# Eight-layer sequence model on eight cores: output weights permuted by their loads, float32r scores for the first maxima, a series sum moved, and the quantised stage by halves

## The chip, the cores and the metric

The kernel runs on the 8 NeuronCores of one Trainium2 chip. Each core computes one of the eight sequences of the batch with its own copy of all weights; the cores exchange nothing. The time is the device time of the slowest core in microseconds (us), a median over runs. On a core, TensorE (PE in the rows, its weight loads PEld), VectorE (DVE), ScalarE (ACT) and GpSimd (POOL) work beside each other and wait for one another through semaphores; SyncE (SP) issues the DMAs. The granted clock in the rows is that of TensorE: 1.00 is 2.4 GHz, 0.50 is 1.2 GHz.

## The reference, cut to what matters

The input x (128 tokens by 128 features per sequence) passes through four attentions and four feed-forward parts, each on a layer norm of x and added to x:

```
x = x + L0_xattn(ln(x), ctx)      # 16 heads of 8, softmax(q k) v, out @ out_w.T + out_b
x = x + L0_ffn(ln(x))             # gelu branch, 8 experts top-2, three rotations expm(gens[i]), gate
x = x + L1_xattn(ln(x), ctx)      # per head a temperature from statistics of the scores, by a small MLP
x = x + L1_ffn(ln(x))             # 8 experts, silu gate
x = x + L2_xattn(ln(x), ctx)      # causal
x = x + L2_ffn(ln(x))             # quantised: below
x = x + L3_xattn(ln(x), ctx)      # linear attention
x = x + L3_ffn(ln(x))             # 8 experts, gelu
```

The quantised part rounds activations per token and weights to -1, 0, 1:

```
_act_quant(x):    scale = 127 / max|x|;  round(x * scale) clipped to -128..127, / scale
_bitlinear(x, w): _act_quant(x) @ _weight_quant(w).T
out = _bitlinear(silu(_bitlinear(x, w_gate)) * _bitlinear(x, w_up), w_down)
```

## The kernel before

Everything of a core's sequence stays on the chip: one 128x128 tile of x, eight banks of PSUM (`bank`), and weights that arrive by some 25 DMAs, all issued by SP in one fixed order (`sp` block): x, the context, the first query and key weights (`load_params(0)`), the first value weights, the generators, biases, `load_params(1)`, small constants, `load_params(2)` and `(3)`, then the experts of the first and second expert stage, `load_params(4)` (quantised weights), `(5)`, and the experts of the last stage. The program of each engine is written out by hand in the order in which it runs; semaphores link them. `keep_clock(n)` are n products of ones by ones that nobody reads; they only keep TensorE at work while it waits.

**The attentions** (`attention(K)`, K = 0, 1, 2 for the first three). Heads are handled in four groups r of four heads s. Scores come twice: `scores(r)` gives them with queries on the partitions, one 512-wide product per group, from which VectorE takes each row's maximum (L832, or L882 for K = 1); `scores_turned` gives them with keys on the partitions, 16 products of 128x128, onto which `less_maxima(r)` (L1271) adds minus the maxima, and whose exponentials (`Ex`, L586) go into `values(r)` (L1284: values `Vz`, sums `Oz`). `Km` holds the keys once per head position s, masked, so that four heads can share a product. For K = 0 and 1 `scores` uses float32 (`qT`, `Km`), for K = 2 already float32r copies (`qTr`, `Kmr`). Between them for K = 0 stand products of the generators' power series (L1424), whose pieces make the rotations.

**The output weights.** `values` leaves the 128 rows of a head output in the order s, r, d (tile s, group r, feature d), while the rows of the weights `wo` stand in the order r, s, d. So `output_weights(K)` (L1397) multiplies the weights by a permuted identity, `ident_by_tile` (made by VectorE, L807), and ScalarE copies the result from PSUM to `wo_by_tile` (L494): for K = 0 behind `less_maxima(3)`, for K = 1 and 2 in the pauses of the temperature MLP of the second attention, with one copy for both, ahead of the exponential `tinv` (L557). The product L1388 uses `wo_by_tile`.

**The layer norms** (`layer_norm(n)` on VectorE): mean and variance, then GpSimd raises variance plus epsilon to -1/2 (L380). For n = 1, ahead of the first expert stage, VectorE copies x (`residual(0)`, L850), centres and scales (L755), and only then adds the last piece of the power series (`series_sum`, L776); TensorE turns the normed x (L1214), then three blocks of the series (L1474), then the router's product follows (L1479), as soon as VectorE has scaled the turned x (L942).

**The quantised stage** (`bit_ffn`), a chain between the engines: centre (L745), largest magnitude (L1109), round (L1111, L1112), turn (L1567), two products for gate and up (L1571, L1572), `keep_clock(14)`; ScalarE makes the silu of the gate by two halves (L675), VectorE multiplies by up (L1126), takes the largest magnitude (L1128), the inverse (L1102), rounds by two halves (L1130, then L1134 to bfloat16), TensorE turns four blocks (L1576), VectorE clips and copies all four at once (L1137), `keep_clock(2)`, four accumulating products (L1583) and the sum onto x (L1140). The weights are quantised by `weight_quant` on VectorE: gate and up (0, 1) in the third attention, down (2) behind `residual(2)` in `bit_ffn`.

## Time and profile before

| | before |
|---|---|
| time, median of 3 runs | 126.27 us (126.23 to 126.68) |
| profiled execution, its own time | 126.18 us |
| its span (first to last instruction, slowest core) | 124.4 us, cores 123.3 to 124.4 |
| busy: PE, DVE, ACT, POOL | 115.9, 72.1, 60.3, 26.0 us |
| chain of waits, share of the span | PE 70%, DVE 16%, ACT 7%, issue 4%, POOL 1% |
| DMA | 14.11 MB, busy up to 47 us, little after |

A profile is of one execution. Busy PE includes the `keep_clock` products (24.6 us), so it does not say how much of PE's work matters; that is read from the chain of waits, which follows the end of the program back through whatever was late, and from the timelines of single stages.

### The profile page before, as it was taken

The numbers are of one execution on the slowest core, as the hardware profiler recorded it, in microseconds if no ns is written. First come the engines' busy times: TensorE is split into PE (matmuls) and PEld (weight loads), VectorE is DVE, ScalarE is ACT, GpSimd is POOL, SyncE is SP. The second block draws the span as 40 slices with busy tenths as digits, with TensorE's granted clock in tenths as the row PEclk, the third lists the DMA queues.
The fourth block names the chain that finished last, engine by engine and source line by source line (L and its number), as shares of the span: only waits on it lengthen the run. The fifth ranks groups of instructions, "written<-read, shape, count | busy, mean of one in ns | idle before, by whom it ended". The sixth has DMA issues, their size and how long they took to land.

```text
span 124.4 us, 2848 instructions; the slowest of 8 cores (123.3 to 124.4 us)
## 1 busy us (share of the span) xinstructions
PE 115.9 (93%) x1083; PEld 102.6 (82%) x1083; DVE 72.1 (58%) x259; ACT 60.3 (48%) x179; POOL 26.0 (21%) x53
## 2 busy tenths in 40 slices
PE   6999997999999999999999989969899898999992
PEld 6968985999998798887799946757889787899991
DVE  1227376533658688366289866768955876331141
ACT  4013822775437899890176450821500344486550
POOL 4156926283003000100950022001001003000000
PEclk9999999999999999869999999999999999999999
DMA  2799998999999995100000000000000000000000
GB/s 50 150 252 302 248 329 285 305 329 290 333 335 336 325 296 241 71 5 0 0 5 0 3 0 3 5 0 0 0 5 0 0 0 0 5 0 3 0 0 24
DMA packets 3616, 14.11 MB, mean 113 GB/s; under 512 B 529, under 2 KB 1298, under 8 KB 2962
## 3 DMA queue, kind: packets, MB, share of 16 engines
q1 hardware_dynamic: 3602, 13.93, 35.9%
q8 instruction: 8, 0.13, 0.5%
q14 instruction: 6, 0.05, 0.1%
HBM read 13.87 MB, written 0.07 MB: 112 GB/s over the span
## 4 chain that ended last, share of the span: by engine, by line
PE 70%; DVE 16%; ACT 7%; issue 4%; POOL 1%; POOLq 0%; DVEq 0%
PE bank L1497 15%; PE bank L1514 11%; PE bank L1410 8%; PE bank L1284 5%; ACT hs L540 5%; PE bank L1424 4%; PE bank L1259 3%; PE bank L1251 2%; PE bank L1335 2%; DVE rinv L841 2%; PE bank L1219 1%; PE bank L1271 1%; PE bank L1388 1%; PE bank L1214 1%; PE bank L1397 1%
## 5 line engine op out<-in xcount | busy, mean ns | idle before, releaser
L1410 PE MATMUL bank<-ones 128*128 128x128 f32 x164 | 24.6, 298 | 1.1 <-POOL ones L386 1.1
L1410 PEld LDWEIGHTS bank<-ones 128*128 128x128 f32 x164 | 22.7, 213 | 1.2 <-POOL ones L386 1.1
L1497 PE MATMUL bank<-xnT,moe 128*128 128x128 f32 x160 | 21.8, 278 | 0.3 <-DVE xnT L751 0.3
L1497 PEld LDWEIGHTS bank<-xnT,moe 128*128 128x128 f32 x160 | 19.5, 192 | 0.7 <-DVE xnT L751 0.7
L637 ACT ACTIVATE hs<-bank,moe 128x128 f32<-128x128 f32 x48 | 13.9, 366 | 8.5 <-PE bank L1497 8.5
L1514 PE MATMUL bank<-moe,hs 128*128 128x128 f32 x120 | 16.6, 277 | 0.3 <-DVE hs L1026 0.3
L1514 PEld LDWEIGHTS bank<-moe,hs 128*128 128x128 f32 x120 | 14.8, 192 | 0.7 <-DVE acc L982 0.4
L380 POOL TENSOR_TENSOR rstd<-veps,neghalf 128x1 f32<-128x1 f32 x7 | 3.9, 557 | 42.4 <-DVE veps L738 42.4
L982 DVE SCALAR_TENSOR_TENSOR acc<-bank,wgt,acc 128x128 f32<-128x128 f32 x16 | 5.6, 349 | 10.2 <-PE bank L1514 10.1
L494 ACT ACTIVATE early<-bank 128x384 f32<-128x384 f32 (+1 forms) x9 | 4.1, 466 | 5.5 <-PE bank L1424 2.4
L1424 PE MATMUL bank<-early 128*128 128x128 f32 x48 | 6.7, 283 | 0.0
L1424 PEld LDWEIGHTS bank<-early 128*128 128x128 f32 x48 | 5.8, 191 | 1.0 <-issue 1.0
L841 DVE RECIPROCAL rinv<-bank 128x128 f32<-128x128 f32 x3 | 2.9, 958 | 5.6 <-PE bank L1284 5.6
L1284 PE MATMUL bank<-Ex,Vz 128*32 128x128 f32 x96 | 5.9, 296 | 0.2 <-ACT Ex L586 0.2
L832 DVE TENSOR_REDUCE negmb<-bank 128x4 bf16<-128x512 f32 x8 | 5.0, 684 | 1.7 <-PE bank L1251 1.7
L586 ACT ACTIVATE Ex<-bank 128x512 f32<-128x512 f32 x8 | 4.3, 598 | 3.3 <-PE bank L1271 3.3
L1259 PEld LDWEIGHTS bank<-qT,Km 32*128 32x128 f32 x96 | 5.0, 186 | 1.0 <-issue 0.7
L540 ACT ACTIVATE hs<-bank,negF 128x128 f32<-128x128 f32 x16 | 5.6, 404 | 0.4 <-DVE negF L882 0.4
L1259 PE MATMUL bank<-qT,Km 32*128 32x128 f32 x96 | 5.7, 279 | 0.0
L633 ACT ACTIVATE hg<-bank 128x256 f32<-128x256 f32 x8 | 3.1, 384 | 5.4 <-PE bank L1497 5.4
L1284 PE MATMUL bank<-Ex,Oz 128*32 128x128 f32 x96 | 5.6, 285 | 0.0
L494 ACT ACTIVATE xnT<-bank 128x128 f32<-128x128 f32 x3 | 0.8, 277 | 9.5 <-PE bank L1214 9.5
(318 smaller groups left out, 220.4 us busy)
## 6 DMA issues: line engine op xcount, KB each, us to landing
moe<-moe_in SPq DMA_DIRECT2D x4, 1028.0 KB, 22.5
moe<-moe_in SPq DMA_DIRECT2D x4, 768.0 KB, 20.8
moe<-moe_in SPq DMA_DIRECT2D x4, 514.0 KB, 13.2
params<-params_in SPq DMA_DIRECT2D x1, 1100.0 KB, 27.1
params<-params_in SPq DMA_DIRECT2D x1, 802.0 KB, 8.8
params<-params_in SPq DMA_DIRECT2D x1, 768.0 KB, 25.4
params<-params_in SPq DMA_DIRECT2D x1, 455.0 KB, 6.7
early<-gens_in SPq DMA_DIRECT2D x1, 384.0 KB, 4.7
```

Source lines behind the costliest of these rows:

```text
L494: copy = lambda dst, src: nc.scalar.activation(dst, src, ACT.Copy)
L540: last = nc.scalar.activation(Ein[:, T * h:T * (h + 1)], bank[S_BANKS[1][r]][:, T * (h % HG):T * (h % HG + 1)], ACT.Exp, bias=negF[:, h:h ...
L637: last = nc.scalar.activation(hs[:, e % RING, 128 * c:128 * (c + 1)], src[:, 128 * c:128 * (c + 1)], ACT.Gelu, bias=expert(m, e)[:, bias_a ...
L832: nc.vector.tensor_reduce(negmb[:, K // 2, HG * r:HG * (r + 1)], bank[S_BANKS[K][r]][:].rearrange("p (s t) -> p s t", s=HG), AX.X, ALU.max ...
L841: link(nc.vector.reciprocal(rinv[:], sums_at(K)))
L982: nc.vector.scalar_tensor_tensor(into, down_at(m, e), w, x[:] if e == 0 else before, ALU.mult, ALU.add).then_inc(acc_done[m], 1)
L1259: mm(bank[ST_BANKS[K][r]][:, cols], Km[rr, cols], qT[rr, K // 2], start=K < 2 and s == 0, stop=True, skip_group_check=True)
L1284: return mm(dst[tile], left, Ex[:, T * h:T * (h + 1)], start=first, stop=True, skip_group_check=True)
L1410: mm(bank[ps][:, 0:128], ones[:], ones[:], start=True, stop=True)
L1424: last = mm(bank[ps + a][:, 128 * k:128 * k + 128], left[:, 1 - a, k, :], right[:, a, k, :], start=True, stop=True)
L1497: last = mm(up_at(m, e)[:, cols], expert(m, e)[:, cols], xnT[:, n], start=True, stop=True)
L1514: last = mm(down_at(m, e), left, right, start=c == 0, stop=c == CHUNKS[m] - 1)
```

## The change

Four edits.

1. **Output weights by their loads.** `output_weights`, `ident_by_tile` and both copies of ScalarE go. `load_output_weights(K)` issues four DMAs for each K, one per tile s, that read the rows of `wo` from memory in the order in which the values leave them: 32 rows of 512 bytes each, 16 KB. Those of K = 0 stand ahead of `load_params(2)`, those of K = 1 and 2 ahead of `load_params(4)`.
2. **float32r scores for the first maxima.** For K = 0 too, `scores` uses `qTr` and `Kmr`. ScalarE writes `qTr` ahead of `qT`, VectorE `Kmr` ahead of `Km`; the turned scores still use the float32 copies, with a wait of their own behind the product of the generators.
3. **The last series sum ahead of the centring** in the layer norm of the first expert stage, and TensorE turns the series' blocks ahead of the normed x.
4. **The quantised stage by halves.** The down weights are quantised in the third attention, with the others. `xn` is written ahead of `veps`. The gate product signals by itself. ScalarE rounds the second half of `hr` while VectorE rounds the first. The turned blocks go to two banks (2 and 5), each pair is clipped and multiplied as soon as it is there; `keep_clock(14)` becomes 12, `keep_clock(2)` goes.

The diff, cut to its core:

```diff
+            def load_output_weights(K):
+                lo = PARAM_AT[f"l{K}_wo"][0]
+                by_tile = params_in[:, lo:lo + D].rearrange("(r s d) n -> s r d n", r=GR, s=HG)
+                for s in range(HG):
+                    sp.dma_start(wo_by_tile[TILE * s:TILE * (s + 1), K], by_tile[s]).then_inc(wo_loaded[K], 16)
...
             sp.dma_start(consts[:, 0:masks], consts_in[:, 0:masks]).then_inc(consts_loaded, 16)
+            load_output_weights(0)
             load_params(2)
...
             load_experts(1)
+            load_output_weights(1)
+            load_output_weights(2)
             load_params(4)
...
-                    act.wait_ge(wo_ps, 3)
-                    copy(wo_by_tile[:, 1:3], bank[1][:, 0:2 * D].rearrange("p (k n) -> p k n", k=2)).then_inc(wo_ready, 1)
...
+                        nc.scalar.activation(qTr[:], src, ACT.Identity, bias=par("l0_bq")).then_inc(q_ready, 1)
                         nc.scalar.activation(qT[:, 0], src, ACT.Identity, bias=par("l0_bq")).then_inc(q_ready, 1)
...
-                        act.wait_ge(wo_ps, 1)
-                        copy(wo_by_tile[:, 0], bank[5][:, 0:D]).then_inc(wo_ready, 1)
...
+                act.wait_ge(scale_ready, 1)
+                nc.scalar.activation(hr[:, HALVES[1]], hh[:, HALVES[1]], ACT.Identity, bias=magic[:],
+                                     scale=hsc[:, 2:3]).then_inc(hr_other, 1)
...
+                if n == 5:
+                    nc.vector.tensor_scalar(xn[:, n], src, mv[:, n, 0:1], None, ALU.subtract).then_inc(xn_ready, 1)
+                    nc.vector.tensor_scalar(veps[:, n:n + 1], mv[:, n, 1:2], EPS, None, ALU.add).then_inc(veps_ready, 1)
+                    return
...
                     residual(0)
+                    series_sum()
...
-                    weight_quant(0, 1)
+                    weight_quant(0, 1, 2)
...
-                nc.vector.scalar_tensor_tensor(Km[:].rearrange("p (s t) -> p s t", s=HG),
-                                               bank[3][:, 0:128].unsqueeze(1).broadcast_to([D, HG, T]), par("l0_bk"), mask,
-                                               ALU.add, ALU.mult).then_inc(km_ready, 1)
+                for masked in (Kmr, Km):
+                    nc.vector.scalar_tensor_tensor(masked[:].rearrange("p (s t) -> p s t", s=HG),
+                                                   bank[3][:, 0:128].unsqueeze(1).broadcast_to([D, HG, T]), par("l0_bk"), mask,
+                                                   ALU.add, ALU.mult).then_inc(km_ready, 1)
...
-                weight_quant(2)
                 dve.wait_ge(asc_ready, 2)
+                dve.wait_ge(gu_ps, 2)
...
-                rounded = [signal(nc.vector.tensor_scalar(hr[:, c], hh[:, c], hsc[:, 2:3], MAGIC, ALU.mult, ALU.add))
-                           for c in HALVES]
+                nc.vector.tensor_scalar(hr[:, HALVES[0]], hh[:, HALVES[0]], hsc[:, 2:3], MAGIC, ALU.mult, ALU.add).then_inc(hr_ready, 1)
+                nc.vector.tensor_scalar(hsc[:, 4:5], hsc[:, 1:2], wsc[:, 0, 2:3], None, ALU.mult)
                 for i, c in enumerate(HALVES):
-                    dve.wait_ge(dchain, rounded[i])
+                    dve.wait_ge(hr_ready, 1) if i == 0 else dve.wait_ge(hr_other, 1)
...
-                dve.wait_ge(hqT_ps, 1)
-                nc.vector.tensor_scalar(hqT[:], bank[2][:].bitcast(bf16)[:, 0:512], -128.0, None, ALU.max).then_inc(hqT_ready, 1)
+                for i, c in enumerate(HALVES):
+                    dve.wait_ge(hqT_ps, i + 1)
+                    nc.vector.tensor_scalar(hqT[:, c], bank[HQT_BANKS[i]][:].bitcast(bf16)[:, 0:256], -128.0, None,
+                                            ALU.max).then_inc(hqT_ready, 1)
...
+                    pe.wait_ge(q_ready, 2)
+                    pe.wait_ge(km_ready, 2)
                     scores_turned(0, 1)
...
+                if m == 0:
+                    pe.wait_ge(pw_summed, 1)
+                    for i in range(3):
+                        last = nc.tensor.transpose(bank[7][:, 128 * i:128 * (i + 1)], pw[:, 0, i, :], ident)
+                    last.then_inc(pw_turned, 1)
                 turn_norm(n)
...
-                mm(bank[0][:], xqT[:], wq[:, 0, :], start=True, stop=True)
+                mm(bank[0][:], xqT[:], wq[:, 0, :], start=True, stop=True).then_inc(gu_ps, 1)
                 mm(bank[1][:], xqT[:], wq[:, 1, :], start=True, stop=True).then_inc(gu_ps, 1)
-                keep_clock(14)
+                keep_clock(12)
```

Below, rows of an engine's program in its order: line, operation, what it writes and reads, shape, and how often it stands there. First TensorE in the first attention, from the scores for the maxima to the first values. Before:

```order
L1251 MATMUL bank<-Km,qT 128x512 x4
L1424 MATMUL bank<-early 128x128 x3
L1259 MATMUL bank<-qT,Km 128x128 x8
L1349 MATMUL bank<-ident,early 128x128 x3
L1271 MATMUL bank<-identb,negmb 128x128 x8
L1259 MATMUL bank<-qT,Km 128x128 x8
L1271 MATMUL bank<-identb,negmb 128x128 x8
L1397 MATMUL bank<-params,ident_by_tile 128x128
L1284 MATMUL bank<-Ex,Vz 32x128 x4
```

And after:

```order
L1270 MATMUL bank<-Kmr,qTr 128x512 x4
L1437 MATMUL bank<-early 128x128 x3
L1278 MATMUL bank<-qT,Km 128x128 x8
L1368 MATMUL bank<-ident,early 128x128 x3
L1290 MATMUL bank<-identb,negmb 128x128 x8
L1278 MATMUL bank<-qT,Km 128x128 x8
L1290 MATMUL bank<-identb,negmb 128x128 x8
L1303 MATMUL bank<-Ex,Vz 32x128 x4
```

The four wide products read the other copies, and the weights' product ahead of the values is gone. Second, TensorE in the temperature MLP of the second attention (`F`, `tmlp`: statistics and layers of the MLP). Before:

```order
L1323 MATMUL bank<-F,w1f 64x16
L1397 MATMUL bank<-params,ident_by_tile 128x128
L1326 MATMUL bank<-tmlp,params 64x16
L1397 MATMUL bank<-params,ident_by_tile 128x128
L1328 MATMUL bank<-params,ones 128x16
L1330 MATMUL bank<-tmlp,params 128x16
L1335 MATMUL bank<-wr,early 128x128 x4
```

And after:

```order
L1342 MATMUL bank<-F,w1f 64x16
L1344 MATMUL bank<-tmlp,params 64x16
L1345 MATMUL bank<-params,ones 128x16
L1347 MATMUL bank<-tmlp,params 128x16
L1352 MATMUL bank<-wr,early 128x128 x4
```

Only the small products of the MLP are left in its pauses. Third, VectorE in the quantised stage, from the copy of x to the sum onto x (`early` is the memory in which `hh`, `hr` and the scaled weights lie). Before:

```order
L850 COPY x<-bank 128x128
L1093 TENSOR_SCALAR early<-early 128x512
L1097 TENSOR_SCALAR wq<-early 128x512
L1126 SCALAR_TENSOR_TENSOR early<-bank,asc,early 128x256 x2
L1128 TENSOR_REDUCE hsc<-early 128x1
L1101 TENSOR_SCALAR hsc<-hsc 128x1
L1102 RECIPROCAL hsc<-hsc 128x1
L1130 TENSOR_SCALAR early<-early,hsc 128x256 x2
L1134 TENSOR_SCALAR hq<-early 128x256 x2
L1135 TENSOR_SCALAR hsc<-hsc,wsc 128x1
L1137 TENSOR_SCALAR hqT<-bank 128x512
L1140 SCALAR_TENSOR_TENSOR x<-bank,hsc,x 128x128
```

And after:

```order
L863 COPY x<-bank 128x128
L1144 SCALAR_TENSOR_TENSOR early<-bank,asc,early 128x256 x2
L1146 TENSOR_REDUCE hsc<-early 128x1
L1114 TENSOR_SCALAR hsc<-hsc 128x1
L1115 RECIPROCAL hsc<-hsc 128x1
L1148 TENSOR_SCALAR early<-early,hsc 128x256
L1149 TENSOR_SCALAR hsc<-hsc,wsc 128x1
L1152 TENSOR_SCALAR hq<-early 128x256 x2
L1155 TENSOR_SCALAR hqT<-bank 128x256 x2
L1159 SCALAR_TENSOR_TENSOR x<-bank,hsc,x 128x128
```

The weights' two steps left this place, one of the two rounding halves went to ScalarE, and the clip became two.

## Rows read from the trace of the kernel before

**Rows 1.** Span and mean granted TensorE clock of two of the cores.

```profile
core 0: 124.4 us, clock 0.986
core 1: 124.1 us, clock 1.000
```

**Rows 2.** Chain of waits, core 0, first attention: start us, us, engine, tile, line.

```profile
8.23 1.14 PE bank L1251 x8
...
13.90 0.28 PE bank L1397 x2
14.17 1.88 PE bank L1284 x64
...
18.65 0.24 PE bank L1388 x2
```

**Rows 3.** Timeline, third attention, float32r scores: start us, us, engine, line, operation, tiles.

```profile
75.72 0.51 PE L1251 MATMUL bank<-Kmr,qTr 32*128 32x512 f32 x4
```

**Rows 4.** Timeline, first attention: masked keys, queries, the four maxima.

```profile
7.33 0.75 DVE L862 SCALAR_TENSOR_TENSOR Km<-bank,params,mask 128x512 f32<-128x512 f32 x1 [2.52 <-PE bank L1229]
...
7.55 0.37 ACT L575 ACTIVATE qT<-bank,params 128x128 f32<-128x128 f32 x1 [1.75 <-PE bank L1234]
...
9.36 2.48 DVE L832 TENSOR_REDUCE negmb<-bank 128x4 bf16<-128x512 f32 x4 [1.28 <-PE bank L1251]
```

**Rows 5.** Timeline, SP's issues of two loads.

```profile
4.37 0.91 SPq L332 DMA_DIRECT2D params<-params_in  x2
```

**Rows 6.** DMA issues, a small load: KB each, us from issue to landing.

```profile
consts<-consts_in SPq DMA_DIRECT2D x1, 12.0 KB, 5.6
```

**Rows 7.** Timeline, second layer norm: series sum, scaling, router.

```profile
20.63 0.55 DVE L776 SCALAR_TENSOR_TENSOR early<-bank,early 128x384 f32<-128x384 f32 x1
...
21.14 0.41 DVE L942 TENSOR_SCALAR xnT<-bank,gammac,params 128x128 f32<-128x128 f32 x1
...
21.62 0.37 PE L1479 MATMUL bank<-params,xnT 128*128 128x8 f32 x2
```

**Rows 8.** Timeline, ScalarE behind the temperature MLP.

```profile
52.33 0.38 ACT L494 ACTIVATE wo_by_tile<-bank 128x256 f32<-128x256 f32 x1
52.61 0.30 ACT L557 ACTIVATE tinv<-logt,log_gain 128x16 f32<-128x16 f32 x1
```

**Rows 9.** Chain of waits, core 0, from the MLP to the output product.

```profile
49.78 0.29 PE bank L1323 x2
...
51.77 2.01 PE bank L1335 x8
...
58.37 1.12 PE bank L1410 x10
```

**Rows 10.** Chain of waits, core 1, the same places.

```profile
49.57 0.29 PE bank L1323 x2
...
58.03 1.12 PE bank L1410 x10
```

**Rows 11.** Windows, core 0: stretch; us; busy PE, PEld, DVE, ACT, POOL; granted clock; DMA, GB/s.

```profile
52.00:52.50 0.50, 0.50 (x3) 0.50 (x3) 0.00 (x0) 0.49 (x2) 0.00 (x0) 0.50 0.00 0
```

**Rows 12.** Timeline, quantised stage, VectorE.

```profile
81.25 0.96 DVE L841 RECIPROCAL rinv<-bank 128x128 f32<-128x128 f32 x1 [1.17 <-PE bank L1284]
...
83.66 0.15 DVE L738 TENSOR_SCALAR veps<-mv 128x1 f32<-128x1 f32 x1
...
89.28 0.61 DVE L1130 TENSOR_SCALAR early<-early,hsc 128x256 f32<-128x256 f32 x2
89.81 0.49 DVE L1134 TENSOR_SCALAR hq<-early 128x256 bf16<-128x256 f32 x2
...
90.75 0.42 DVE L1137 TENSOR_SCALAR hqT<-bank 128x512 bf16<-128x512 bf16 x1 [0.33 <-PE bank L1576]
```

**Rows 13.** Chain of waits, core 0, quantised stage.

```profile
86.44 0.23 PE bank L1572
...
91.71 1.39 PE bank L1410 x12
```

More of the change, by code:

```diff
@@ L257, in build @@
         vz_ready, tanh_gate = sem("vz_ready"), sem("tanh_gate")
-        wo_ps, wo_ready = sem("wo_ps"), sem("wo_ready")
+        wo_loaded = [sem(f"wo_loaded{K}") for K in range(3)]
         negF_ready, w1_made, stat_ready, stat_half, feat_ready, mlp_ps, mlp_ready, logt_ready, tinv_ready, ein_ready = [sem(n) for n in (
@@ L1249, in scores @@
                     dst = bank[S_BANKS[K][r]]
-                    left, right = (qTr, Kmr) if K == 2 else (qT[:, 0], Km)
+                    left, right = (qT[:, 0], Km) if K == 1 else (qTr, Kmr)
                     mm(dst[:], left[rr], right[rr], start=K < 2, stop=True).then_inc(s_ps, 1)
@@ L1386, in attention @@
                 pe.wait_ge(oT_ready, K + 1)
-                pe.wait_ge(wo_ready, 1 if K == 0 else 2)
+                pe.wait_ge(wo_loaded[K], 16 * HG)
                 mm(out_of(K), oT[:, K], wo_by_tile[:, K], start=False, stop=True).then_inc(out_ps, 1)
@@ L1392, in attention @@
                     product_half(mid, high, 6, 0).then_inc(gen_ps, 1)
-            def output_weights(K, ps, at):
-                pe.wait_ge(ident_made, 4)
-                pe.wait_ge(params_loaded[K + 1], 16)
-                mm(bank[ps][:, at:at + D], ident_by_tile[:], par(f"l{K}_wo"), start=True, stop=True).then_inc(wo_ps, 1)
             def causal(r):
@@ L1469, in experts @@
                     keep_clock(1)
-                else:
-                    pe.wait_ge(pw_summed, 1)
-                    for i in range(3):
-                        last = nc.tensor.transpose(bank[7][:, 128 * i:128 * (i + 1)], pw[:, 0, i, :], ident)
-                    last.then_inc(pw_turned, 1)
                 pe.wait_ge(xnT_ready, TURN[n])
```

54 lines of the change are left out of this document (26 added, 28 removed).

## The prediction

> **What bounds the kernel now.** I read four views, from the whole to the parts. First the cores: the time is that of the slowest, core 0, with a span of 124.4 us; core 1 needs 124.1 [rows 1]. All run the same program, so an edit that shortens the chain of core 0 shortens theirs too. The profiled execution took 126.18 us; 126.18 - 124.4 = 1.78 us lie outside the span and are taken as unchanged. It lies 0.09 below the median of 126.27, which I add at the end. Second, the chain of waits. Over the whole span PE holds 70% of it and DVE 16%, but what an edit is worth is read where it stands. In the first attention the chain runs through PE alone: the scores from 8.23, without a step of another engine the output weights' product at 13.90, the values from 14.17, the output product at 18.65 [rows 2]. What PE is spared there arrives at the end, until something else is late. Third, the timelines around the second layer norm and the MLP [rows 7, 8]. Fourth, the quantised stage, where no engine is full: every step waits for the one before, so each shortened step counts.
>
> **The change part by part.**
>
> *float32r scores.* The four float32 products hold the chain for 1.14 us [rows 2]; the same four, 32 rows by 512 columns, took 0.51 in the third attention in float32r [rows 3]. Gain 1.14 - 0.51 = **0.63 us**. They start no later: `Kmr` takes the place of `Km`, `qTr` that of `qT`, and both end where these ended, 7.33 + 0.75 = 8.08 and 7.92 [rows 4]. Three things may be late next. (a) The new wait, for `qT` and `Km`, has all further work of PE queued behind it. `Km` is now written second, until about 8.08 + 0.75 = 8.83; the scores end at 8.23 + 0.51 = 8.74 and the generators' product stands between, so PE reaches the wait later than 8.83. Without that cover it would cost 0.1. (b) The generators' product itself waits for ScalarE's copy of V, now behind a second query copy: 7.55 + 2 x 0.37 = 8.29, plus at most 0.38 for the copy (the largest plain copy in the rows, [rows 8]), 8.67, still ahead of 8.74. (c) The four maxima now start behind `Km`, at about 8.9 instead of 9.36, and end 2.48 later [rows 4], at 11.4; the last is wanted just ahead of the product that stood at 13.90, now at 13.27. Bounds: 0.46, if the maxima set the pace after all and only their shift arrives, to 0.63.
>
> *Output weights, first attention.* The product ahead of the values holds the chain for 0.28 us [rows 2], and goes: **0.28 us**. The values wait for exponentials too; these hang on the maxima's products of PE and move with them. DVE's reordered identity and ScalarE's copy lie off the chain: nothing.
>
> *The loads.* The output product waits for four loads, at 18.65 - 0.91 = 17.74 in the new time. SP issues two loads in 0.91 us [rows 5], so four take 1.82, from 4.37 to 6.19; a small load (12 KB) landed 5.6 us after its issue [rows 6], which gives 11.8, almost 6 us early. They push every later load of SP's queue by 1.8 us, the eight others the quantised weights and what follows by 3.6. No load is on the chain behind the first scores in this profile, so I cost this at nothing; were it late, PE would stand with everything behind L1388 queued. The Trainium skill, "DMA: Bandwidth & Descriptors", section Rules for kernel authors, advises against just this: coalesce, since transfers under 64 KB are mostly overhead. Its rule would make it a loss if the loads followed one another; that is the third rival, priced there from rows.
>
> *Series sum.* It took 0.55 us on DVE between the centring and the scaling of the turned x [rows 7]. Now it runs while GpSimd makes the deviation, for which DVE waited anyway. But the router starts at 21.62, and the scaled `xnT` ends at 21.14 + 0.41 = 21.55: the router waits for the scaling, and that for the turned x and not for the sum alone. The chain names the sum, but the other branch is 0.1 behind at most. I take **0**; between -0.1 (the sum delays the centring) and +0.3.
>
> *Output weights, second attention.* ScalarE's copy stood ahead of `tinv`, which everything up to the values waits for: the start moves from 52.61 to 52.33 [rows 8], **0.28 us**. The two products of PE filled pauses of the MLP; on core 0, where PE had the half clock, they also stood in line ahead of L1335 [rows 9], so both ways to the values shorten by about the same. Bounds: +0.4 if PE's share counts in full, -0.7 if the clock falls at a worse place (second rival).
>
> *Quantised stage.* (a) The third pair of weight steps, two of 128x512, at 0.42 each by the nearest row of that shape [rows 12], 0.84, goes to a place where DVE waited 1.17 us for the values [rows 12]: nothing; it would cost if over 1.17. (b) `xn` ahead of `veps`: `veps` takes 0.15, of which half is overlapped, **0.07**. (c) The gate product signals by itself: ScalarE need not wait for the up product, which holds 0.23 of the chain [rows 13]; **0.21**, a little being overlapped. (d) Rounding by halves. Before: two halves at 89.28 (0.61 for both), two more from 89.81 (0.49), the clip at 90.75 to 91.17 [rows 12], that is 1.89 from the scale on. After: one half (0.34, the pair less a spacing of 0.27) and its signal put the first `hq` at +0.40 instead of +0.53; the second starts 0.24 behind, at +0.64, and ScalarE's half (a plain 128x256 copy took 0.38, [rows 8]) is done by then. The second pair of turns and its clip follow at the distance of before, 90.75 - 89.81 - 0.24 = 0.70, so at +1.34, and half a clip takes about 0.29, an estimate between 0.21 and 0.42: +1.63 instead of +1.89. Two of the four products have run by then, 0.04 more. I take **0.30**; it is 0.1 if each signal between the engines costs 0.1 more than now, 0.5 if the turns of one pair take half as long as those of both. Sum of the stage: 0.07 + 0.21 + 0.30 = **0.58**.
>
> Together 0.63 + 0.28 + 0 + 0.28 + 0.58 = **1.77 us**. 126.18 - 1.77 = 124.41; with 0.09 to the median, **124.5 us**.
>
> **The rivals.**
>
> *1. The clock falls in the quantised stage.* There go two of 14 filling products and two more, so PE stands longer between gate and down. Behind stand six fillers that hold 1.39 us of the chain [rows 13]; at half the clock they take 1.39 more. 124.5 + 1.4 = **125.9**. Against it: the stretch from the rounding to the end of the clip is 1.89 us [rows 12], and core 1 went through the longer MLP at full clock [rows 1]. It decides if the granted clock reads 0.50 from 91 us on.
>
> *2. The clock falls at a worse place of the MLP.* On core 0 it stood at 0.50 (1.2 GHz) around 52 us [rows 11], after the small products; on core 1 it stayed at 1.00. From L1323 to the fillers core 0 took 58.37 - 49.78 = 8.59, core 1 58.03 - 49.57 = 8.46 [rows 9, 10]: 0.13 as it falls now, since ScalarE sets the pace there. With two products fewer it may fall on all cores; at 0.13 that changes little. But if the half clock covers the values, which take 1.88 at full clock in the first attention [rows 2], the half of that which ScalarE does not hide, 0.9, would stick out. 124.5 + 0.9 - 0.13 = **125.3**. The Trainium skill, "TensorE: Matmul & The Clock Gate", Part 1, says that the slow clock is the default and activity releases it, which speaks against taking fillers out. By that rule more cores fall than now; that core 0 and core 1 differ under one program shows the place to be on the edge.
>
> *3. The loads come late, and the kernel is slower.* The mechanism: the small loads wait for one another in SP's queue, each landing before the next starts. At 5.6 us each [rows 6] the fourth lands at 4.4 + 22.4 = 26.8, 9.1 us behind the 17.7 at which it is wanted: 124.5 + 9.1 = **133.6**. It decides from 3.3 us a load on, (17.7 - 4.4) / 4. Against it: the two loads issued within 0.91 us [rows 5] show no such wait at issue.
>
> *4. Little arrives.* The first attention keeps only what the maxima move, 0.46 instead of 0.91, and the halves give 0.1: 124.5 + 0.45 + 0.2 = **125.2** (rounded up).
>
> **How the numbers follow.** The forecast, 124.5, gets 0.66, with an own range of 123.9 to 125.0 by the bounds of its terms. Rival 1 gets 0.08, rival 2 0.13, rival 3 0.03, rival 4 0.10. The range of 8 in 10 reaches from 123.8 to 125.6: it leaves out rivals 1 and 3 and the edges. A measurement can tell about 0.5%, 0.63 us, from no change; so faster means under 125.64, slower over 126.90. Faster: forecast, rivals 2 and 4, 0.89. The same: rival 1, 0.08. Slower: rival 3, 0.03.
>
> **What would show it.** In the profile after, on the slowest core: the four scores take about 0.5 instead of 1.14, and the values of the first attention start about 0.9 earlier against the scores; `xn` of the second norm starts as soon as the deviation is there, and the router keeps its distance to the norm; `tinv` follows the table load directly; from the scale of `hh` to the sum onto x the stage is about 0.3 shorter, and the silu starts behind the gate product instead of the up product. I am wrong if a DMA stands on the chain ahead of the first output product, if the clock reads 0.50 in the quantised stage, or if the values of the second attention, not the exponentials, end last at half the clock.

## The result, and the profile after

The changed kernel takes 124.72 us (median of 4 runs, 124.63 to 124.80), the kernel before in the same comparison 126.25. The ratio is 0.9864, with a 95% interval of 0.984 to 0.9888: 1.53 us less, where 1.77 was forecast. The profiled execution took 124.68 us, with a span of 123.0. Executions in which the four cores of one die ended over 1% later than the other four at a lower clock are left out of all figures below; an expectation that counts them has 80% where the table has 72 of 88.

Four cores of the changed kernel: span and mean granted clock, as in [rows 1]:

```profile
core 1: 121.8 us, clock 1.000
core 2: 122.3 us, clock 1.000
core 3: 122.9 us, clock 0.986
...
core 6: 123.0 us, clock 0.986
```

In the kernel before's profile three of eight cores were under 1.00, now five are, and the two that end last, 6 and 3, are among them.

Chain of waits of core 6, first attention (start us, us, engine, tile, line); it answers to [rows 2]:

```profile
7.84 0.51 PE bank L1270 x3
...
12.87 1.89 PE bank L1303 x64
...
17.34 0.24 PE bank L1406 x2
```

The scores take 0.51 instead of 1.14, the weights' product between the maxima and the values is gone, and none of the new loads stands ahead of the output product. The chain does begin with a DMA, a load of the first weights that lands at 6.21, ahead of the first scores; on cores 4 and 5 of the kernel before it begins with one too. From the scores to the output product it was 18.65 - 8.23 = 10.42 in [rows 2] and is 17.34 - 7.84 = 9.50.

Chain of core 6 and then of core 2, from the last product of the MLP's first layer to the output product; it answers to [rows 9] and [rows 10]:

```profile
48.40 0.30 PE bank L1342 x2
...
50.95 0.32 ACT tinv L564
...
51.80 3.97 PE bank L1303 x64
...
57.13 0.49 PE bank L1406 x2
```

```profile
48.76 0.30 PE bank L1342 x2
...
51.31 0.32 ACT tinv L564
...
52.16 2.93 PE bank L1303 x64
...
56.45 0.49 PE bank L1406 x2
```

Up to the values both cores need 3.40 us. Then core 6 takes 3.97 for the values and core 2 takes 2.93. The granted clock tells why. Windows of core 6: stretch; us; busy PE, PEld, DVE, ACT, POOL; granted clock; DMA share, GB/s.

```profile
52.00:52.50 0.50, 0.50 (x9) 0.35 (x7) 0.50 (x2) 0.50 (x3) 0.00 (x0) 0.50 0.16 66
...
54.00:54.50 0.50, 0.50 (x16) 0.50 (x12) 0.00 (x0) 0.47 (x2) 0.00 (x0) 0.50 0.00 0
...
55.50:56.00 0.50, 0.50 (x9) 0.30 (x2) 0.21 (x1) 0.00 (x0) 0.00 (x0) 1.00 0.00 0
...
87.00:91.00 4.00, 3.27 (x30) 2.74 (x29) 3.28 (x13) 1.40 (x2) 0.00 (x0) 1.00 0.02 4
```

The half clock covers nearly all of the values, from 51.80 to 55.77. On core 0 before it was there around 52.0 to 52.5 [rows 11], where the values began only at 53.71 by its timeline. In the quantised stage, the last of these windows, the clock is 1.00. Ahead of the fall TensorE had waited 0.63 us for the exponentials.

Where the fall comes sets what it costs. From L1342 to the output product the three cores at full clock take 7.69 to 7.71. Of the five others, two take 7.84 and 7.89 (0.50 from about 49.6 on), one 8.23 (from 51.0), and cores 6 and 3 take 8.73 and 8.89 (from 51.9, over the values). In the kernel before the five cores at full clock took 7.95 to 7.97, the three others 8.04, 8.11 and 8.24.

The other thing that makes a core end late is its start: the first scores begin at 7.29 to 8.23 over the cores before, at 7.30 to 8.21 after. From there to the core's last instruction the cores at full clock took 116.0 to 116.1 before and 114.1 after, which is 2.0 less on all of them; core 6 took 115.2.

VectorE and ScalarE in the quantised stage, timeline of core 6; it answers to [rows 12]:

```profile
80.49 0.96 DVE L854 RECIPROCAL rinv<-bank 128x128 f32<-128x128 f32 x1 [0.49 <-PE bank L1303]
...
88.08 0.16 DVE L1115 RECIPROCAL hsc<-hsc 128x1 f32<-128x1 f32 x1
88.28 0.35 DVE L1148 TENSOR_SCALAR early<-early,hsc 128x256 f32<-128x256 f32 x1
88.28 0.60 ACT L684 ACTIVATE early<-early,magic,hsc 128x256 f32<-128x256 f32 x1 [0.48 <-DVE hsc L1115]
...
88.68 0.54 DVE L1152 TENSOR_SCALAR hq<-early 128x256 bf16<-128x256 f32 x2
...
89.34 0.54 DVE L1155 TENSOR_SCALAR hqT<-bank 128x256 bf16<-128x256 bf16 x2
...
90.26 0.35 DVE L1159 SCALAR_TENSOR_TENSOR x<-bank,hsc,x 128x128 f32<-128x128 f32 x1 [0.38 <-PE bank L1596]
```

The clip's halves start 0.66 behind `hq` and end at 89.88, 1.60 after the rounding began at 88.28; before, it was 1.89 from 89.28 to 91.17 [rows 12]. The weights' third pair took its time from the wait ahead of `rinv`, 0.49 instead of 1.17.

### The profile page after: what moved, and what is told of

Read it like the earlier page. It is cut to its first block, busy times and chain, and to the rows that moved or that the text cites. A ratio compares the mean times of both kernels' runs of the same rounds, so it can differ in the third digit from the quotient of the medians.

```text
span 123.0 us, 2821 instructions; the slowest of 8 cores (121.6 to 123.0 us)
## 1 busy us (share of the span) xinstructions
PE 112.6 (92%) x1065; PEld 99.5 (81%) x1065; DVE 72.8 (59%) x259; ACT 60.7 (49%) x179; POOL 26.0 (21%) x53
## 4 chain that ended last, share of the span: by engine, by line
PE 62%; DVE 17%; ACT 9%; issue 5%; DMA 4%; SPq 1%; POOLq 0%; POOL 0%; DVEq 0%
PE bank L1510 15%; PE bank L1527 11%; PE bank L1303 6%; ACT hs L550 5%; PE bank L1437 4%; DMA params<-params_in 4%; PE bank L1423 3%; PE bank L1278 3%; PE bank L1270 2%; DVE rinv L854 2%; PE bank L1238 1%; PE bank L1290 1%; ACT L560 1%; PE bank L1406 1%; PE bank L1233 1%
## 5 line engine op out<-in xcount | busy, mean ns | idle before, releaser
L1423 PE MATMUL bank<-ones 128*128 128x128 f32 x156 | 22.3, 289 | 1.1 <-POOL ones L396 1.1
L1423 PEld LDWEIGHTS bank<-ones 128*128 128x128 f32 x156 | 20.7, 206 | 1.2 <-POOL ones L396 1.1
L1303 PE MATMUL bank<-Ex,Vz 128*32 128x128 f32 x96 | 7.0, 322 | 0.8 <-ACT Ex L568 0.6
L1303 PE MATMUL bank<-Ex,Oz 128*32 128x128 f32 x96 | 6.5, 311 | 0.0
L1303 PEld LDWEIGHTS bank<-Ex,Vz 128*32 128x32 f32 x96 | 4.2, 126 | 1.5 <-issue 1.1
```

Of the source, the lines that this page charges most:

```text
L1303: return mm(dst[tile], left, Ex[:, T * h:T * (h + 1)], start=first, stop=True, skip_group_check=True)
L1423: mm(bank[ps][:, 0:128], ones[:], ones[:], start=True, stop=True)
```

## The experiments

**What they ask.** My theory after the result: the four edits bring what was forecast on a core at full clock, and a part of it goes again where the clock falls in the MLP of the second attention. The rivals: one of the terms was too large; or what falls does not hang on the change. In each row the ratio is to the kernel before on the same chip; the first two groups ran on one chip, the third on another, and the kernel before has 14 to 16% at half clock in all three. "At half clock" counts the cores with a mean granted clock under 0.99, over all runs compared. In the profiles read core by core, that is one stretch at 0.50, in the MLP or the values behind it (in a few cases two in a row). I call this a fall; the output product is that of the second attention where the MLP is meant, and a filler is one product of `keep_clock`.

| kernel | median us (before) | ratio, 95% interval | at half clock |
|---|---|---|---|
| before (first group) | 126.32 | | 21 of 136 |
| before (second group) | 126.26 | | 17 of 104 |
| before (third group) | 126.11 | | 32 of 224 |
| changed kernel | 124.72 (126.25) | 0.9864, 0.984 to 0.9888 | 23 of 32 |
| float32r scores alone | 125.90 (126.26) | 0.9963, 0.9947 to 0.9979 | 33 of 72 |
| the same, 0.63 us delayed | 126.09 (126.11) | 1.0000, 0.998 to 1.0021 | 10 of 96 |
| weights by loads alone | 126.38 (126.32) | 0.9999, 0.9986 to 1.0012 | 72 of 88 |
| the same, two products kept | 125.82 (126.11) | 0.9967, 0.9946 to 0.9989 | 28 of 96 |
| series sum alone | 126.07 (126.11) | 1.0003, 0.9975 to 1.0031 | 20 of 96 |
| quantised stage alone | 125.53 (126.32) | 0.9942, 0.992 to 0.9963 | 8 of 48 |
| changed, two fillers of ones | 124.75 (126.32) | 0.9868, 0.9847 to 0.9888 | 22 of 40 |
| changed, seven fillers of ones | 125.51 (126.32) | 0.9933, 0.9913 to 0.9953 | 23 of 48 |
| changed, two products of weights | 124.70 (126.26) | 0.9874, 0.9856 to 0.9892 | 15 of 32 |
| changed, four fillers of ones | 124.64 (126.11) | 0.9880, 0.9837 to 0.9922 | 17 of 40 |
| changed, rounding on VectorE | 125.26 (126.26) | 0.9907, 0.987 to 0.9943 | 27 of 32 |
| changed, one clip | 125.33 (126.26) | 0.9926, 0.9903 to 0.9949 | 25 of 32 |

**Weights by their loads, alone.** The kernel before with edit 1 of the four, its part of the diff above and nothing else:

```diff
+            load_output_weights(0)
...
+            load_output_weights(1)
+            load_output_weights(2)
...
-                    output_weights(1, 1, 0)
...
-                    output_weights(2, 1, D)
...
-                    output_weights(0, 5, 0)
```

> The kernel before with the output weights permuted by their loads, and nothing else. By the forecast's terms 0.28 in the first attention and 0.28 in the second: 126.25 - 0.56 = 125.7, no load on the chain. By the theory that the two products in the MLP held the clock: the cores that end last lose 0.9 to 1.0 in the values, so only the first attention's 0.28 and ScalarE's 0.28 stand against it: 126.25 - 0.56 + 0.9 = 126.3 to 126.6, no gain. By the rival of the late loads, over 130, with a DMA ahead of the first output product.

Measured 126.38, a ratio of 0.9999: the edit alone gives nothing. The chain of core 3, which ends last there (the context's products L1335, the values L1286, the output product L1387):

```profile
50.84 2.00 PE bank L1335 x8
52.84 3.82 PE bank L1286 x64
...
58.10 0.42 PE bank L1387 x2
```

TensorE is not idle between these products, and they run at half speed: eight of L1335 take 2.00, where core 0 before, at half clock too, took 2.01 [rows 9]. This core's mean clock is 0.973: it has two stretches at 0.50 in a row, and takes 9.10 from the last statistics product to the output product. The five other cores that fell have one, and take 7.74 to 7.94. From the scores to the output product, by the timelines, the first attention is shorter by 0.28 on each of the eight cores (10.25 to 9.97; a product's row in a timeline begins a little earlier than in the chain), so that term is whole. No DMA stands ahead of the output product. The second attention's term is whole too where the clock holds: from the first scores to the end the two cores at full clock (2 and 5) take 115.5, where the kernel before took 116.0 to 116.1, the forecast's 0.56 less. On the core that ends last the gain is taken away in the second attention, by the clock. Here 82% of the cores fall, before 15%.

**The same, with two products kept in the MLP.** Is it the lack of the two products, or the other place in time, or ScalarE's missing copy?

```diff
                     mm(hidden, w1f[:, 2], F[:, 2], start=False, stop=True).then_inc(mlp_ps, 1)
+                    mm(bank[1][:, 0:0 + D], ident, par("l1_wo"), start=True, stop=True)
...
+                    mm(bank[1][:, D:D + D], ident, par("l2_wo"), start=True, stop=True)
```

> The kernel before with the output weights by their loads, where two products of weights (unread, the same sizes) stay at their places in the MLP; ScalarE's copies and the product of the first attention go. With the loads alone 80% of the cores fell to the half clock in the MLP (kernel before: 15%) and the time was 126.38. Theory: the lack of the two products makes the fall; then under 30% of the cores fall, and the forecast's 0.56 arrives: 125.7 to 125.8. Rival: the fall comes from ScalarE's missing copies or from the other place in time, not from the products; over 50% fall, 126.0 to 126.4.

Measured 125.82: 0.29 faster than before instead of 0.56, and 29% of the cores at half clock instead of 82%. So the lack of the products makes most of the falls, as the theory had it, not all of them; the time misses the theory's 0.56 by half, and in all 12 runs the core that ends last is one that fell. On core 0, at full clock:

```profile
48.43 0.29 PE bank L1325 x2
...
51.83 2.93 PE bank L1286 x64
...
56.12 0.49 PE bank L1391 x2
```

From L1325 to the output product that is 7.69; core 1 of the kernel before, at full clock, took 7.97 there (57.54 - 49.57, [rows 10] and the line below). The 0.28 of ScalarE's copy is whole, with the products of TensorE in their places.

```profile
57.54 0.49 PE bank L1388 x2
```

**float32r scores, alone.** The kernel before with edit 2 and nothing else:

```diff
-                    left, right = (qTr, Kmr) if K == 2 else (qT[:, 0], Km)
+                    left, right = (qT[:, 0], Km) if K == 1 else (qTr, Kmr)
```

> The kernel before with float32r scores in the first attention, and nothing else. Forecast's term: 0.63, so 126.32 - 0.63 = 125.69, the scores 0.51 instead of 1.14; by the lower bound (the maxima set the pace) 0.46, 125.86. The two products in the MLP stay, so by the theory that their lack makes the clock fall, about 15% of the cores are at 0.986 as in the kernel before. Rival: the clock falls more often because the MLP comes earlier; then over half of the cores are at 0.986 and the time is 126.0 to 126.3.

Measured 125.90: 0.36 of 0.63. The timelines show the term whole on all eight cores: scores to output product 9.62 instead of 10.25. But 46% of the cores fall, with both weight products in the MLP. Chain of core 5, which is one of them (mean clock 0.986): the values L1286 take 3.37.

```profile
49.15 0.29 PE bank L1325 x2
...
52.83 3.37 PE bank L1286 x64
...
57.56 0.49 PE bank L1392 x2
```

The rival is not met to the letter (it asked for over half of the cores and 126.0), but the share is three times that of the kernel before (16% in this group): the theory that only the lack of products matters falls.

**The same, delayed by 0.63 us.**

```diff
+                    keep_clock(3, 5)
                     output_weights(0, 5, 0)
```

> The kernel before with float32r scores in the first attention, and three filling products (0.63 us) ahead of the output weights' product there, so that all behind it comes at the time of the kernel before. With the scores alone 46% of the cores fell to the half clock in the MLP, 35 us later, where the program is the same as before (15%), and the time was 125.90 instead of 125.69. Theory: the time at which the MLP comes sets whether the clock falls there; then the share goes back to 10 to 20% and the time is 126.2 to 126.35. Rival: it is the float32r products or the longer work of VectorE and ScalarE themselves; then the share stays over 40% and the time is 126.4 to 126.6.

Measured 126.09, a ratio of 1.0000, with 10% of the cores at half clock. With the delay the second attention comes when it came before, and the falls are as rare as before. So the MLP's same products in the same order fell on 46% of the cores 0.63 us earlier and on 10% here. The three fillers stand some 35 us ahead of the MLP; that they act by something else than the delay is not excluded by this run alone.

**Fillers in the changed kernel's MLP.** Attempts to get the clock back in the changed kernel. First two fillers where the products stood:

```diff
                     mm(hidden, w1f[:, 2], F[:, 2], start=False, stop=True).then_inc(mlp_ps, 1)
+                    keep_clock(1, 1)
...
                     mm(bank[2][0:64, NH:2 * NH], par("t_w2")[0:64], tmlp[:, 0], start=True, stop=True).then_inc(mlp_ps, 1)
+                    keep_clock(1, 1)
```

> The changed kernel with one filling product (ones by ones) at each of the two places of the temperature MLP where the products of the output weights stood. In the changed kernel's profile the granted clock fell on five of eight cores, and on the two that end last (cores 6 and 3) it read 0.50 over the values of the second attention, which took 3.97 and 4.13 us instead of 2.93. Theory: the two small products that went had held the clock, so the fall came later and onto the values. Then with the fillers the fall, if any, lies ahead of the values again, from the last statistics product to the fillers behind the output product it is 8.2 to 8.4 us on every core instead of up to 9.38, and the time is 0.6 to 0.9 below the changed kernel's 124.72: 123.8 to 124.1. Rival: where the clock falls does not hang on these two products; then some core still has values at about 4 us and the time stays at 124.6 to 124.8.

Measured 124.75, 55% of the cores: a miss for my theory in its first form. The falls are fewer and milder (in its profile the five cores that fell take 8.03 to 8.35 from L1342 to the output product, where the changed kernel's took up to 8.89), but the time is the changed kernel's. Then two products of weights at the same places, the diff of the products kept:

> The changed kernel with two products of weights (first and second wo, by the identity, unread) at the places of the temperature MLP where the products of the output weights stood: the same sizes and places as the two fillers of ones tried before, but data in the place of ones. With the fillers of ones the granted clock still fell on 22 of 40 cores, against 21 of 136 in the kernel before. Theory: what fills a pause counts by its place and length, not by its data; then this repeats the fillers of ones, 124.6 to 124.8, with about half of the cores at a mean clock of 0.986. Rival: the two products held the clock as they were, and ones do not; then about 15% of the cores fall and the time is 124.0 to 124.4.

Measured 124.70, 47%. Data in the place of ones makes no difference that can be told; about half of the cores fall either way, as with the scores alone, where the products also stand and the MLP comes earlier. Then seven fillers:

```diff
+                    keep_clock(2, 1)
                     pe.wait_ge(mlp_ready, 1)
...
+                    keep_clock(1, 1)
                     mm(bank[3][:, 0:NH], ones[0:1], par("t_b3")[0:1].broadcast_to([1, NH]), start=True, stop=False)
...
                     last.then_inc(ctx_ps, 1)
+                    keep_clock(4, 1)
```

> The changed kernel with seven filling products in the pauses of the temperature MLP: two behind the first layer, one behind the second, four behind the products of the linear attention's context (L1352), ahead of the values, where TensorE waited 0.63 us for the exponentials. Theory: the clock falls because TensorE pauses here; filled, it stays at 1.00 on all eight cores, values take 2.9 us everywhere, and the time goes to that of the undisturbed cores, 122.3 + 1.7 = 124.0 (123.8 to 124.1), or 0.1 more if the fillers delay the values. Rival: the fall is only moved again; some core has 0.50 over the values or behind them, 124.4 to 124.8.

Measured 125.51: neither. The share stays at 48%, and the fillers (L1426) stand in the way. Chains of core 0, at full clock in the MLP, and of core 4, at half clock:

```profile
48.33 0.29 PE bank L1342 x2
48.61 0.64 PE bank L1426 x4
...
51.62 0.89 PE bank L1426 x8
...
56.23 0.49 PE bank L1409 x2
```

```profile
48.41 0.29 PE bank L1342 x2
...
52.53 1.70 PE bank L1426 x8
54.23 1.93 PE bank L1303 x64
...
57.52 0.49 PE bank L1409 x2
```

On core 0 the stretch is 7.90 instead of 7.69: two fillers in a pause of 0.36 make the second layer wait. On core 4 the values begin 1.64 later than on core 0, counted from L1342 (core 0's begin at 52.51): half of that, 0.81, is the last four fillers, which take 1.70 instead of 0.89, and the other half the eight products ahead of them, 1.91 instead of 1.09. To the output product it is 9.11. A filler costs most when it did not hold the clock.

Last, one filler in each of four pauses:

```diff
+                    keep_clock(1, 1)
                     pe.wait_ge(feat_ready, 2)
...
+                    keep_clock(1, 1)
                     pe.wait_ge(mlp_ready, 1)
...
+                    keep_clock(1, 1)
                     mm(bank[3][:, 0:NH], ones[0:1], par("t_b3")[0:1].broadcast_to([1, NH]), start=True, stop=False)
...
                     last.then_inc(ctx_ps, 1)
+                    keep_clock(1, 1)
```

> The changed kernel with four single filling products, one in each pause of TensorE between the last statistics and the values of the second attention (pauses of 0.22, 0.36, about 0.4 and 0.33 us; a filler holds TensorE for 0.21), so that none should stand in the way of the exponentials. With two fillers 55% of the cores fell to the half clock, in the changed kernel 72%. Theory: filling more of the pauses lowers the share at no cost on the path; under 40% of the cores fall, the stretch from the last statistics product to the output product stays at 7.7 us on the cores at full clock, time 124.2 to 124.6. Rival: pauses of this size do not decide the fall; the share stays about 50%, and fillers at half clock stand ahead of the values, 124.7 to 125.0.

Measured 124.64, 43%: the fillers cost nothing at full clock (7.69 to 7.70 on all five such cores) and the share is lower, though both it and the time lie just outside of what the theory asked. The time differs from the changed kernel's by less than can be told, as with the two fillers and the two products; the seven fillers are slower. The shares do differ: the last two rows of the table, whose MLP is the changed kernel's, have 52 of 64 cores at half clock on the chip on which two fillers have 22 of 40 and two products of weights 15 of 32.

**The quantised stage, alone and in two parts.** First the kernel before with edit 4 and nothing else:

```diff
-                    weight_quant(0, 1)
+                    weight_quant(0, 1, 2)
...
-                keep_clock(14)
+                keep_clock(12)
```

> The kernel before with the quantised stage by halves (with the down weights quantised earlier, the centring ahead of the variance, the gate's own signal), and nothing else. Forecast's term 0.58: 125.67. By the changed kernel's trace the stage was 0.72 shorter: 125.53. Rival: the stage's gain was in part that of another edit or of another core, then it is under 0.4 here, over 125.85. In the trace: from the up and gate products to the sum onto x 0.6 to 0.8 shorter than before's on the slowest core.

Measured 125.53, 0.79 less, with 17% of the cores at half clock as before: the one edit behind the MLP arrives whole. On every core of its profile it is 2.17 to 2.18 from the start of the inverse scale to the sum onto x; before it was 2.65 to 2.67. The two parts are undone in the changed kernel. The rounding on VectorE:

```diff
-                act.wait_ge(scale_ready, 1)
-                nc.scalar.activation(hr[:, HALVES[1]], hh[:, HALVES[1]], ACT.Identity, bias=magic[:],
-                                     scale=hsc[:, 2:3]).then_inc(hr_other, 1)
...
+                for c, rounded in zip(HALVES, (hr_ready, hr_other)):
+                    nc.vector.tensor_scalar(hr[:, c], hh[:, c], hsc[:, 2:3], MAGIC, ALU.mult, ALU.add).then_inc(rounded, 1)
```

> The changed kernel with both halves of the rounding of hh on VectorE, as in the kernel before; the clips stay halved. In the changed kernel's trace ScalarE's half took 0.60 beside VectorE's 0.35, and the second hq followed the first without a pause. From the inverse scale to the sum onto x the changed kernel takes 90.26 - 88.28 = 1.98. By the forecast, VectorE's second half (0.27 more of DVE) delays hq by 0.13 and the rest follows: 2.1, time +0.1. Rival: the whole 0.27 arrives: 2.25, time +0.27. If nothing changes here, ScalarE's half is not what shortened the stage.

2.39 on every core, 0.21 more: ScalarE's half is worth 0.21, between the two expectations. (Those count from the inverse's end, 0.20 behind its start.) Its median, 125.26, is 0.5 above the changed kernel's, and 84% of its cores fell, though it is the same program up to 81 us: medians of kernels that were not run together differ by more than this edit, and I read its price from the stage alone.

One clip:

```diff
-                for i, c in enumerate(HALVES):
-                    dve.wait_ge(hqT_ps, i + 1)
-                    nc.vector.tensor_scalar(hqT[:, c], bank[HQT_BANKS[i]][:].bitcast(bf16)[:, 0:256], -128.0, None,
-                                            ALU.max).then_inc(hqT_ready, 1)
+                dve.wait_ge(hqT_ps, 2)
+                nc.vector.tensor_scalar(hqT[:], bank[2][:].bitcast(bf16)[:, 0:512], -128.0, None, ALU.max).then_inc(hqT_ready, 1)
```

> The changed kernel with one clip of all four turned blocks, as in the kernel before; the rounding stays shared with ScalarE. In the changed kernel the clips took 0.54 for both, from 89.34. By the forecast the clip by halves is worth about 0.13 to 0.2 (half a clip, and two products that run beside the second half): inverse scale to sum onto x 2.1 to 2.2 instead of 1.98. By the trace, where the stage gained 0.18 more than forecast in the halves, it is worth 0.3 or more: 2.3. The two fills that stand in the kernel before between turn and products are not put back.

2.49 to 2.51, 0.32 more. Timeline of core 0 with one clip:

```profile
87.32 0.16 DVE L1115 RECIPROCAL hsc<-hsc 128x1 f32<-128x1 f32 x1
...
88.82 0.42 DVE L1154 TENSOR_SCALAR hqT<-bank 128x512 bf16<-128x512 bf16 x1 [0.38 <-PE bank L1587]
...
89.82 0.35 DVE L1157 SCALAR_TENSOR_TENSOR x<-bank,hsc,x 128x128 f32<-128x128 f32 x1 [0.57 <-PE bank L1594]
```

From the end of the clip to the sum it is 89.82 - 89.24 = 0.58, with halves 90.26 - 89.88 = 0.38: 0.20 of the 0.32 is the two products that have run by then, and 0.12 is left for the clip itself.

**Series sum, alone.** The kernel before with edit 3 and nothing else:

```diff
                     residual(0)
+                    series_sum()
```

> The kernel before with the last series sum ahead of the centring, and nothing else. Forecast: 0 (between 0.1 slower and 0.3 faster), so 126.26, within 126.0 to 126.4; output product to router's product 2.97 as before. Rival: the sum's 0.55 us on the chain arrives in part: 125.8 to 125.95 and a distance of 2.5 to 2.7.

Measured 126.07 against 126.11, a ratio of 1.0003: nothing. Timeline of core 0: the turned blocks of the series (L1468) stand ahead of the turned x now, and the router (L1479) still starts behind the scaled x.

```profile
19.86 0.55 PE L1468 MATMUL bank<-ident,early 128*128 128x128 f32 x3 [0.30 <-DVE early L777]
...
20.61 0.41 DVE L942 TENSOR_SCALAR xnT<-bank,gammac,params 128x128 f32<-128x128 f32 x1 [0.42 <-PE bank L1214]
...
21.08 0.39 PE L1479 MATMUL bank<-params,xnT 128*128 128x8 f32 x2 [0.51 <-DVE xnT L942]
```

## Why the prediction was right, and where it was off

The range held the time, and so did the forecast's own range of 123.9 to 125.0. That 124.72 lies so near to 124.5 is in part luck: the quantised stage gave more than forecast and the second attention, on the cores that end last, took some away. One of the prediction's own signs of being wrong did appear, the values of the second attention ending last at half the clock. A second one, a DMA on the chain ahead of the first output product, is there by its words only: it is the load of the first weights and none of the new ones. By its steps:

- **float32r scores, 0.63.** Right to the hundredth: 10.25 to 9.62 on all cores with that edit alone. The maxima did not set the pace; the lower bound of 0.46 was not needed.
- **Output weights, first attention, 0.28.** Right: 10.25 to 9.97 alone, 9.34 with both edits.
- **The loads, 0.** Right in the time, since nothing waited for them, but mis-sized: I let SP issue one in 0.46 us from [rows 5], and the first four took 0.69 each. The delay of 3.6 for what stands behind the eight others did not come: SP is through with all loads no later than before (below). The Trainium skill, "DMA: Bandwidth & Descriptors", section Rules for kernel authors, advises against transfers this small; the trace shows an overhead at SP's issue, 0.69 against 0.46, and none of these loads on the chain.
- **Series sum, 0.** Right, for the reason given: the router waits for the scaled x.
- **Output weights, second attention, 0.28.** Right on a core at full clock: by the timelines, 7.96 from the last statistics product to the output product before, 7.69 after. Wrong on the cores that set the time. Core 6 takes 57.13 - 48.40 = 8.73, core 0 before took 57.89 - 49.78 = 8.11 ([rows 9] and the line behind this list): a loss of 0.62 where the sum has a gain of 0.28. This is the second rival, and its price, 0.9, was near: 8.73 - 7.69 = 1.04. I gave it as one case against the forecast; it came as a share of the cores, 23 of 32 instead of about one in seven, and the time is the maximum over eight cores. I also hung it on the two products alone; the float32r scores, with both products in place, raise the share as well.
- **Quantised stage, 0.58.** More than forecast: 9.16 to 8.43 from the output product to the sum onto x on the slowest cores, 0.73. Centring ahead of the variance (0.07) and the gate's own signal (0.21) are as forecast: from the output product to the silu 86.69 - 82.59 = 4.10 by the chain before, 3.83 now. The halves were mis-sized: 0.48 (2.66 to 2.18 from the inverse scale to the sum) instead of 0.30. The clip's end I had at +1.63, it came at +1.60; the two products that run ahead of the last half clip I had at 0.04, they are worth 0.20.
- **The clock in the quantised stage (first rival).** It did not fall there on any core.

Core 0 before, output product of the second attention (chain), then output product and sum onto x around the quantised stage (timeline):

```profile
57.89 0.49 PE bank L1388 x2
```

```profile
82.59 0.49 PE L1388 MATMUL bank<-wo_by_tile,oT 128*128 128x128 f32 x2 [0.99 <-DVE oT L842]
...
91.75 0.35 DVE L1140 SCALAR_TENSOR_TENSOR x<-bank,hsc,x 128x128 f32<-128x128 f32 x1 [0.57 <-PE bank L1583]
```

The same output product on core 6 after (its sum onto x is shown above, at 90.26):

```profile
81.83 0.49 PE L1406 MATMUL bank<-wo_by_tile,oT 128*128 128x128 f32 x2 [0.99 <-DVE oT L855]
```

Together, at full clock, the terms measure 0.91 + 0 + 0.27 + 0.73 = 1.91, more than the 1.77 forecast; by the spans it is 2.0. The median gained 1.53. The 0.4 to 0.5 between is what I put down to the falls in the MLP; it is read as a difference, and no run measures it alone. The two profiles bear it out: the span shortened by 124.4 - 123.0 = 1.4. The fall took 0.14 from core 0 before (8.11 against 7.97) and 0.7 after (123.0, against 122.3 of core 2, the last of the cores at full clock), 0.56 more, and 1.4 + 0.56 is again 2.0. The Trainium skill, "TensorE: Matmul & The Clock Gate", Part 1, calls the slow clock the default and activity what releases it. By that rule, taking two products out would bring more falls, and with the weights by loads alone the runs agree: 72 of 88 cores, and 28 of 96 with the two products put back. Why the share rises with the float32r scores alone, where the MLP keeps all its products, it does not say.

What stays open: why 0.63 us of delay changes the share from 46% to 10%, and so whether a version exists that keeps all four edits and the clock. Fillers or products at two to four places, tried in four forms, brought the share to 43 to 55%. The spans on record hold a clue that no run follows up. In the kernel before, none of the 215 cores with a span under 124.0 fell, and 70 of the 249 others did, while a fall costs only 0.07 to 0.27 there. At full clock a core's span differs from another's only by the start of its first scores, so it is the cores that start late that fall. Late cores fall in the one kernel, and coming 0.63 earlier brings more falls in the other: the time since a core's first instruction is not the whole of it.

## What to carry to other kernels

An edit that shortens a chain also moves everything behind it, and a stretch of many small products and pauses may then lose the full clock although its own program is unchanged: of the 0.63 us that arrived on every core at the first output product, 0.36 was left in the time. Read the granted clock of every core, not only of the slowest, count how many fall and see where: in one profile a fall cost 0.15 on one core and 1.20 on another; a term that is whole on the cores at full clock can be gone in the slowest. Where a stage hands work from engine to engine, halves pay where products can start before the last copy ends: here that was 0.20 of the 0.32 of the halved clip.

## What was not expected of the hardware

SP's issues of the strided loads of the output weights, timeline of the changed kernel's core 6:

```profile
4.39 2.75 SPq L339 DMA_DIRECT2D wo_by_tile<-params_in  x4
7.18 0.92 SPq L332 DMA_DIRECT2D params<-params_in  x2
...
14.34 13.19 SPq L339 DMA_DIRECT2D wo_by_tile<-params_in  x8
...
29.80 5.69 SPq L349 DMA_DIRECT2D moe<-moe_in  x4
```

And of core 6 of the kernel before, the last loads of the queue:

```profile
14.59 22.26 SPq L342 DMA_DIRECT2D moe<-moe_in  x4
```

Four took 2.75 us, 0.69 each, where two large loads took 0.92. The eight behind the experts' loads took 13.19, 1.65 each, but that is no price of a strided load: in the kernel before SP's queue stands at the same time without them, four expert loads taking 22.26, and it is through at 36.85, against 35.49 after. Nothing waited for what came behind, so it cost nothing here. ScalarE's rounding half of 128x256 took 0.60 us where a plain copy of that size took 0.38 [rows 8]; it was hidden all the same. And the share of cores that lose the clock in the MLP went from 46% to 10% when three fillers, 0.63 us, were put 35 us ahead of it.
